# First batch of a cross-attention and FFN kernel: three weight splits moved from VectorE to GpSimd, and two orders changed

### What is the reference?

```python
x = x + xattn(layernorm(x), ctx, ctx)      # q, k, v with biases, softmax over 512 keys, one head of 512
x = x + ffn(layernorm(x))                  # one 512 x 512 layer

# xattn:
q = query @ Wq.T + bq;  k = ctx @ Wk.T + bk;  v = ctx @ Wv.T + bv
attn = softmax(q @ k.T);  out = attn @ v
# ffn:
lilora_weight = up_aux @ (lora_up @ (lora_down @ down_aux))
out = h @ W.T + b + h @ lilora_weight.T
```

### What does the change do?

In the first batch only:

- The low parts of W11, W21 and W22 are made by GpSimd (`los_of_wf`, right behind the weight sums T1 to T4) and no longer by VectorE at the end of its first part. VectorE waits for them (`wf_lo_set`) ahead of the first `x1`.
- GpSimd's further work of the batch is interleaved: two rows of `add_bv`, the low parts of T1 to T4, two rows of `add_bv`, then the low parts of the next batch's normalized x with the `rstd_of_x1` steps between them.
- On VectorE the low part of the last quarter of G (`lo_of_g(3)`) stands ahead of `first_dot(0, 3)` and the statistics of the next batch; before, it stood behind both.

```diff
--- before.py
+++ after.py
@@ -677,6 +677,12 @@
                 pool.wait_ge(wt_sum, 2)
                 pool.tensor_tensor(t4, w21, t2, ALU.subtract).then_inc(wt_sum, 1)
 
+            def los_of_wf():
+                for n, (w, rows, columns) in enumerate(((W11, 0, 0), (W21, 1, 0), (W22, 1, 1))):
+                    pool.wait_ge(wf_hi_set, n + 1)
+                    pool.tensor_tensor(wf_lo[:, w, :, :], w_quarter(wfT_raw, rows, columns), full(wf_hi[:, w, :, :]),
+                                       ALU.subtract).then_inc(wf_lo_set, 1)
+
             def los_of_wf_sums():
                 pool.wait_ge(wt_sum, 4)
                 for n, w in enumerate((T1, T2, T3, T4)):
@@ -715,15 +721,25 @@
                     rstd_of_x(b + 1)
                 if first:
                     sums_of_wf()
+                    los_of_wf()
                     pool.wait_ge(bias_in, 2 * DMA)
-                for j in range(NT):
-                    add_bv(b, slot, j)
-                if first:
+                    add_bv(b, slot, 0)
+                    add_bv(b, slot, 1)
                     los_of_wf_sums()
-                    for c in range(NT):
-                        lo_of_xn(b + 1, c)
+                    add_bv(b, slot, 2)
+                    add_bv(b, slot, 3)
+                    lo_of_xn(b + 1, 0)
+                    lo_of_xn(b + 1, 1)
+                    rstd_of_x1(b, 0)
+                    lo_of_xn(b + 1, 2)
+                    rstd_of_x1(b, 1)
+                    lo_of_xn(b + 1, 3)
+                    rstd_of_x1(b, 2)
                     q_dot_bk_of(b + 1, next_slot)
+                    rstd_of_x1(b, 3)
                 else:
+                    for j in range(NT):
+                        add_bv(b, slot, j)
                     for j in range(NT):
                         add_b(b - 1, past_slot, j)
                     lo_of_quarter(b - 1, A22, HI_A22, SUM_S1)
@@ -742,8 +758,9 @@
                         lo_of_xn(b + 1, c)
                 if last:
                     w12_of_sums()
-                for j in range(NT):
-                    rstd_of_x1(b, j)
+                if not first:
+                    for j in range(NT):
+                        rstd_of_x1(b, j)
 
             every_batch(pool, step)
             for j in range(NT):
@@ -861,10 +878,6 @@
                 dve.wait_ge(wv_hi_set, c + 1)
                 lo_of(wv_lo[:, c, :], wvT_raw[:, c, :], wv_hi[:, c, :], wv_lo_set)
 
-            def lo_of_wf(w, rows, columns, n):
-                dve.wait_ge(wf_hi_set, n)
-                lo_of(wf_lo[:, w, :, :], w_quarter(wfT_raw, rows, columns), wf_hi[:, w, :, :], wf_lo_set)
-
             def inverse_sum(b, j):
                 dve.wait_ge(p_set, count(b, j))
                 dve.reciprocal(inv_sum[:, j:j + 1], row_sum[:, j:j + 1]).then_inc(inv_set, 1)
@@ -917,6 +930,7 @@
                 if first:
 
                     dve.wait_ge(wt_sum, 4)
+                    dve.wait_ge(wf_lo_set, 3)
                 else:
                     take(b - 1, past_slot, bank_u, 0, 0, FROM_A11)
                     take(b - 1, past_slot, bank_a12, 0, 0, FROM_A12, TOOK_A11)
@@ -1018,13 +1032,15 @@
                     lo_of_wv(1)
                     lo_of_wv(2)
                     lo_of_wv(3)
+                    lo_of_g(3)
                     first_dot(0, 3)
                     for j in range(NT):
                         stats_of_next(j)
                 means_of_next()
                 dot_of_next(1, spare[:, 1, :])
-                lo_of_g(3)
-                if first:
+                if not first:
+                    lo_of_g(3)
+                else:
                     wf_sums()
                 if not first and not last:
                     dve.wait_ge(dot_set, count(b + 1, 1))
@@ -1068,9 +1084,6 @@
                     first_lo_of_p(1)
                     first_dot(1, 2)
                     first_dot(1, 3)
-                    lo_of_wf(W11, 0, 0, 1)
-                    lo_of_wf(W21, 1, 0, 2)
-                    lo_of_wf(W22, 1, 1, 3)
                 else:
                     dve.wait_ge(p_turned, count(b - 1, 3))
                     sum_of_x1(whole_S4, full(A12[1]), ALU.subtract, whole_S2, SUM_S2)
```

### Where does the old version spend its time?

The page is one execution under the profiler, slowest core; times in us unless marked ns, Lnnn a source line. Parts: engine busy times, 40 slices in busy tenths (PEclk is TensorE's granted clock), DMA queues, the critical chain, the costliest instruction groups (busy, mean ns, idle before and its releaser), DMA issues.

```text
span 1758.4 us, 28983 instructions
## 1 busy us (share of the span) xinstructions
PE 1749.0 (99%) x8944; PEld 1497.9 (85%) x8944; DVE 1389.9 (79%) x2742; ACT 795.0 (45%) x1410; POOL 1170.5 (67%) x1197
## 2 busy tenths in 40 slices
PE   9999999999999999999999999999999999999999
PEld 7788888888888888888888888888888888888888
DVE  6878877888878788778888787887787887878855
ACT  5545444445444454444454444444444544444432
POOL 3766776677666667766776766677667767666764
PEclk9999999999999999999999999999999999999999
DMA  7255455554445554555545555445555455554532
GB/s 247 51 128 104 111 123 125 129 116 98 122 123 124 128 99 113 123 125 128 116 97 125 123 124 137 96 108 123 124 125 120 94 125 124 123 135 96 111 82 73
DMA packets 843491, 206.56 MB, mean 117 GB/s; under 512 B 790862, under 2 KB 791118, under 8 KB 843364
## 3 DMA queue, kind: packets, MB, share of 16 engines
q1 hardware_dynamic: 843364, 204.94, 50.1%
HBM read 73.75 MB, written 33.55 MB: 61 GB/s over the span
## 4 chain that ended last, share of the span: by engine, by line
PE 97%; DVE 1%; ACT 0%; DMA 0%; issue 0%; SPq 0%; POOL 0%; DVEq 0%; POOLq 0%
PE bank_gv L1122 13%; PE bank_gv L1120 13%; PE bank_gv L1121 13%; PE bank_af L1120 7%; PE bank_af L1121 7%; PE bank_af L1122 7%; PE bank_s L1120 7%; PE bank_s L1122 7%; PE bank_s L1121 7%; PE bank_s L1140 6%; PE bank_s L1139 6%; PE bank_s L1137 6%; DVE wf_lo L759 0%; DMA x_sb<-in_wk 0%; PE bank_s L1127 0%; DVE row L781 0%
## 5 line engine op out<-in xcount | busy, mean ns | idle before, releaser
L631 POOL TENSOR_TENSOR xnT_lo<-xnT_lo,xnT_hi 128x512 fp32r<-128x512 f32 x124 | 156.9, 1299 | 167.6 <-DVE gT_lo L759 167.6
L452 ACT ACTIVATE row<-x_sb,offset,rstd 128x512 f32<-128x512 f32 x128 | 104.1, 813 | 264.4 <-POOL offset L652 264.3
L812 DVE TENSOR_TENSOR x_sb<-bank_s,x_sb 128x512 f32<-128x512 f32 x217 | 147.0, 689 | 96.1 <-PE bank_s L1140 94.8
L1120 PE MATMUL bank_af<-v_hi,gT_hi 128*128 128x512 f32 x512 | 201.3, 393 | 4.1 <-DVE v_lo L759 3.9
L1120 PE MATMUL bank_s<-ctx_hi,gT_hi 128*128 128x512 f32 x512 | 199.4, 389 | 1.5 <-DVE gT_lo L937 1.5
L1121 PE MATMUL bank_af<-v_lo,gT_hi 128*128 128x512 f32 x512 | 200.6, 392 | 0.0
L1122 PE MATMUL bank_af<-v_hi,gT_lo 128*128 128x512 f32 x512 | 200.2, 391 | 0.0
L1120 PE MATMUL bank_gv<-wv_hi,ctx_hi 128*128 128x512 f32 x512 | 199.5, 390 | 0.0
L1120 PE MATMUL bank_gv<-xnT_hi,m_hi 128*128 128x512 f32 x512 | 199.3, 389 | 0.0
L1122 PE MATMUL bank_s<-ctx_hi,gT_lo 128*128 128x512 f32 x512 | 199.2, 389 | 0.0
L1121 PE MATMUL bank_gv<-wv_lo,ctx_hi 128*128 128x512 f32 x512 | 199.2, 389 | 0.0
(11 more groups left out here) (172 smaller groups left out, 4696.0 us busy)
## 6 DMA issues: line engine op xcount, KB each, us to landing
x_sb<-in_x SPq DMA_DIRECT2D x128, 256.0 KB, 3.6
ctx_raw<-in_ctxT SPq DMA_DIRECT2D x32, 1024.0 KB, 5.5
out<-x_sb SPq DMA_DIRECT2D x127, 256.0 KB, 2.3
xnT_lo<-xn_blocks SPq DMA_DIRECT2D x496, 64.0 KB, 2.1
x1T_lo<-rows_blocks SPq DMA_DIRECT2D x496, 64.0 KB, 2.1
gT_lo<-rows_blocks SPq DMA_DIRECT2D x496, 64.0 KB, 2.1
x_sb<-in_wq SPq DMA_DIRECT2D x4, 256.0 KB, 4.6
x_sb<-in_wk SPq DMA_DIRECT2D x4, 256.0 KB, 5.2
```

Source lines behind the costliest of these rows:

```text
L452: act.activation(row[:, j % 2, :], x_sb[:, slot, j, :], ACT.Identity, bias=offset1[:, j:j + 1], scale=rstd1[:, j:j + 1]).then_inc(xn1_set, 1)
L631: pool.tensor_tensor(xnT_lo[:, c, :], full(xnT_lo[:, c, :]), full(xnT_hi[:, c, :]), ALU.subtract).then_inc(xnT_lo_set, 1)
L812: dve.tensor_tensor(y, halves(bank_), y, ALU.add).then_inc(f_taken, 1)
L1120: pe.matmul(bank_[:, :], l_hi, r_hi, start=(c == 0), stop=False)
```

### How long did it take before?

| | |
|---|---|
| time, median of 3 runs | 1760.91 us (1759.88 to 1762.75) |
| profiled execution: time, span | 1760.25 us, 1758.4 us |
| TensorE busy | 1749.0 us, 99% of the span |
| VectorE busy | 1389.9 us, 79% |
| ScalarE busy | 795.0 us, 45% |
| GpSimd busy | 1170.5 us, 67% |
| chain that ended last | TensorE 97%, VectorE 1% |

### Did it help?

New time over old: 0.9963, so close to no change.

The change makes the kernel 6.7 us faster: 1753.82 us (median of 7 runs, 1752.91 to 1756.12) against 1760.54 us for the kernel before, timed beside it (1759.84 to 1762.75). The ratio is 0.9963, 95% interval 0.9953 to 0.9973.

What follows compares the result with a forecast made beforehand. The prediction took TensorE, 99% busy, to bound the kernel. It summed -6.7 - 0.2 + 0.3 = -6.6 us to 1754.3 us, 8 times in 10 between 1752.3 and 1757.4, faster by over 0.2% with 0.87.

Steps and rivals of the forecast that it cites:

- The half clock: TensorE behind its wait for low parts of V, first batch: 13 matmuls at granted clock 0.50, costing 2.84 us, all to go.
- the first stop: TensorE's 1.49 us wait at the first score product: mostly comes back at the transposes, 0.2 us kept.
- The 0.3 us for GpSimd: GpSimd's last low part of the next x ends at 75 us, against 75.1 when wanted; may stop TensorE some 0.3 us.
- the second stop: TensorE's wait at the first output product for low parts of V: 3.88 + 2.84 = 6.7 us, all should go.
- The way to the other side: GpSimd, contended for SBUF, delivers next x's low parts 3 us late, clock halves: 1760.5 us; within 0.2% given 0.10.

### Why was the prediction right, and where its steps missed?

**The main cause.** Before, VectorE wrote the low parts of three FFN weight quarters (5.13 us from 61.03 us on, first read by TensorE at 112.7) ahead of the last two low parts of V, and TensorE stood idle for 3.88 us for the first of these two. Behind that stop the granted clock was 0.50, the 1.2 GHz level, and 13 matmuls took 5.86 us where 3.02 would do. Both costs are gone once the splits no longer stand there: with GpSimd taking the splits in its new order, and the low part of G left where it was, the kernel took 1753.74 us against 1760.38, and the whole change 1753.82 against 1760.54. The prediction, 1754.3 us, put the gain there, 3.88 + 2.84 = 6.7 us, and that is where it was. Counted by the starts of the matmuls, against 0.227 us from one to the next elsewhere in the output products, the stop cost 4.05 us and the slow stretch 2.99, together 7.0; the run without the move of the low part of G had gained 7.02 us when the third batch began.

**It is the place in the list, not the engine.** With the three splits left on VectorE but put behind the last low part of V (and the low part of G moved as in the change), the kernel took 1754.76 us, and with them spread over VectorE's idle time 1754.43 us, against 1760.06 before: 5.3 and 5.6 us of the 6.7, with no work taken off VectorE and GpSimd's list as it was before. What is left, about 1 us, is stops further on: with the splits in one piece one of 1.83 us, for the x1 rows right behind them in VectorE's list; with the splits spread two of 0.67 and 0.34 us, for low parts of G that came late. The trace puts that down to GpSimd: in its old order it made an inverse deviation at 70.11 us (68.70 with the whole change), and VectorE stood idle 1.79 us for the rows that need it. The move of the low part of G that is in both runs brought 0.9 us alone by the medians (1759.46 against 1760.38, ratio 0.9983 to 1.0002, so not told apart from nothing) and does not explain them.

**The half clock is a cost of its own.** With one split moved and two left, TensorE stopped for 1.55 and 0.47 us at that place, the granted clock stayed at 1.00, and the first batch became 4.39 us shorter: 1.7 us for the split and 2.7 us for the slow stretch that did not come. The kernel's time, 1757.53 us against 1760.38, shows only 2.9 us of it, with an interval of 1.6 to 4.9 us; its traced execution lost 3.1 us again in five later batches, that of before 0.5 us. So that the half clock has a price of its own is shown by the traces, not by the times. The Trainium skill, page "TensorE: Matmul & The Clock Gate", section "Wait — 56ns, not 53.3ns?", gives 426.7 ns from start to start for 512 columns at the lower clock; the trace agrees, with 0.42 to 0.43 us for 11 of the 13 matmuls at 0.50 and 0.58 to 0.59 for the other two. For the upper clock it gives 215.7 ns; here it was 227 to 232 ns, and the measurement decides.

**The step that missed: the first stop.** Before the change TensorE also stood 1.49 us ahead of the first score product, for the last low part of G. The prediction said that this stop would mostly come back at the transposes of the probabilities, since their shift would be even 0.7 us later, and kept 0.2 us. The place was right: TensorE waited 0.85 us there for ScalarE. The size was not. The shift ended 0.4 us earlier (46.97 against 47.38), not later: moving the low part of G ahead of the statistics also took it out from between the statistics and the weight sums, and VectorE's idle time ahead of the aggregation shrank from 0.58 to 0.16 us, so nothing was added behind it. The first batch kept 0.8 us of the stop. Then the second batch gave 0.63 us back: 0.2 us at its fourth G product, which began at 80.30 us, 0.06 us after the low part of G that it waits for, and 0.4 us at its first output product, where the profile names no engine that it waited for; the cause of that part stays open. Without the move the second batch lost nothing, and the kernel took the same time. The net, 0.1 us by the start of the third batch, came close to the 0.2 us forecast by luck: two errors cancelled.

**The 0.3 us for GpSimd did not come.** The estimate was that GpSimd would end the last low part of the next x at 75 us, just when TensorE wants it. It ended at 72.82, and TensorE came to it at 74.10. Three splits took 3.79 us instead of the estimated 4.5, and the four low parts of the next x 5.1 us instead of the 5.86 before. The likely reason is that VectorE's splits no longer ran beside them: in the two runs that kept the splits on VectorE, at 63 to 70 us, the four took 6.36 and 5.95 us, and in the other run that had moved them to GpSimd but kept its old order, 5.04 us.

Term by term, by the starts of the matmuls up to the third batch, the change gained 7.0 us at the second stop and 0.1 at the first and lost nothing to GpSimd, where the prediction had 6.7, 0.2 and a loss of 0.3; the medians of the times show 6.7 us in all against 6.6 forecast.

**The way to the other side was real, but held off by the order.** The prediction's rival was that GpSimd would deliver the low parts of the next x 3 us late, stop TensorE and halve the clock again. With the whole change but GpSimd's old order, just that happened, through another item: the inverse deviation of the first x1 rows came at 72.14 instead of 68.70 us, VectorE stood idle 5.00 us for what hangs on it, TensorE stopped 2.80 us in the second batch, the clock fell to 0.50, and the kernel took 1758.21 us against 1760.38. So with the splits on GpSimd, between half (3.83 of 7.15 us by the start of the third batch) and two thirds (4.4 of 6.7 us by the medians) of the gain hangs on the new order of GpSimd's list. The prediction counted GpSimd's low parts and did not follow this chain.

### What carries over to other kernels?

- When an engine is late for the one that bounds the kernel, look at what stands ahead of the late item in its list, and when that is needed: moving 5 us of unurgent work behind the urgent items, together with one low part of G, got 5.3 of 6.7 us without any other engine's help.
- Price a stop of TensorE with the matmuls behind it: by the starts of the matmuls the stop of 3.88 us, with the slow ones behind it, cost 7.0 us, one of 1.55 us only 1.8.
- When a list gets longer, follow each item in it to its reader, the small ones too: a 0.56 us operation that came 3.4 us late cost 4.4 us.

### What did the runs show of the hardware that was not expected?

- Stops of TensorE of 1.83 us, and of 1.55 and 0.47 us close together, left the granted clock at 1.00; matmuls at 0.50 followed at once on stops of 2.80 and 3.88 us, and on one of 3.89 us three matmuls later, behind a further 0.47 us. The slow stretch was 5.9 us long in one run and about 2.7 us in two others, so its cost cannot be read from the stop's length alone.
- The same split of 128x512 on VectorE took 1.64, 1.07 and 0.68 us in one run; the first two ran while GpSimd made low parts of its own, the last beside GpSimd operations on four columns, one of which took 0.68 us where its neighbours took 0.20. The Trainium skill, page "SBUF — State Buffer", section "SBUF: two separate sides", says that a VectorE operation with two SBUF inputs and a GpSimd operation that reads SBUF shut each other out for a whole instruction. These durations agree with waiting inside the operation. The kernel before has the operation without company: its low parts of Wv, of the same form and with both inputs in SBUF, ran at 34.81 us while GpSimd was idle, three in 1.89 us, where the three FFN splits beside GpSimd's low parts took 5.13 us.
